# Windowed attention: two steps of the loop handled as one unit on three engines

### Which function is being tuned?

```python
neigh = gather(feats, inds)                                  # ten neighbours in each of four orders
gf = concat([broadcast(center), neigh - center], -1)
x16 = stacked(gf)[..., perm].astype(float16)                 # 10 x (heads * 32) for every point
scores = einsum('bihd,bjhd->bhij', qh, qh) / sqrt(32)
attn = softmax(scores, -1)
out = einsum('bhij,bjhd->bihd', attn, qh) @ W_lin.T + b_lin
h = lrelu(instance_norm(einsum('oc,bnkc->bonk', W_conv, out), (2, 3))).max(-1)
```

### What does the change do?

The loop runs over 22 pairs of steps a pass (the last one a single step). VectorE, ScalarE and GpSimd handle a pair with one instruction where there were two, over tiles twice as wide; the scores of a pair lie in two neighbouring PSUM banks, and so do the transposes. TensorE's matmuls are as many and as large as before. The difference, the exponentials and the weights share one buffer, written in place, of three slots. Scores, transposes, transposed weights and output sums now have one buffer for a pair each, where each step had one of two. The sum and the reciprocal of a pair come at the end of its own unit on VectorE and `normalise` follows in the same unit on GpSimd; two pieces of preparation follow each unit. The stages of a pair lag by one and two pairs.

```diff
+PAIRS = (STEPS + 1) // 2
-        bank = [ctx.enter_context(nc.psum_tensor(f"bank{i}", [128, 512], F32)) for i in range(8)]
+        banks = ctx.enter_context(nc.psum_tensor("banks", [128, 8, 512], F32))
+        bank = [banks[:, i, :] for i in range(8)]
-        dif = sb("dif", [128, 2, BH * COLS], F32)
-        ex = sb("ex", [128, 2, BH * COLS], F32)
-        at = sb("at", [128, 2, BH * COLS], F32)
+        soft = sb("soft", [128, 3, 2, BH * COLS], F32)
...
+        def subs(t):
+            return min(2, STEPS - 2 * t)
...
-                    plan.setdefault(7 + j, []).append(lambda j=j: prepare(p + 1, j))
+                    plan.setdefault(3 + j // 2, []).append(lambda j=j: prepare(p + 1, j))
-                    plan.setdefault(11 + 2 * j, []).append(lambda j=j: after(0, j))
+                    plan.setdefault(5 + j, []).append(lambda j=j: after(0, j))
...
             # GpSimd
+            def normalise(p, t):
+                s, n = PAIRS * p + t, subs(t)
                 pool.wait_ge(S["r_ready"], s + 1)
-                freed(pool, s, "aT_psum")
-                g.tensor_tensor(by_head(at[0:ROWS, k, :]), by_head(ex[0:ROWS, k, :]),
-                                spread(heads(rs[0:ROWS, k, :]), SPAN), ALU.mult).then_inc(S["a_ready"], 1)
+                v = by_head(soft[0:ROWS, s % 3, 0:n, :])
+                g.tensor_tensor(v, v, spread(heads(rs[0:ROWS, s % 2, 0:n, :]), SPAN), ALU.mult).then_inc(S["a_ready"], 1)
-            def step(p, t, k):
-                if t + 1 >= STEPS:
-                    if t + 1 == STEPS and p + 1 < len(PASSES):
-                        form_x(p + 1, 0, 1 - k)
-                else:
-                    form_x(p, t + 1, 1 - k)
-                behind(normalise, p, t - 1, 1 - k)
+            def step(p, t):
+                if t + 1 < PAIRS:
+                    form_x(p, t + 1)
+                elif p + 1 < len(PASSES):
+                    form_x(p + 1, 0)
+                normalise(p, t)
...
             # TensorE
+            def scores(p, t):
-                freed(pe, s, "d_ready")
+                freed(pe, s, "d_ready", 1)
+                for a in range(subs(t)):
...
-            def step(p, t, k):
-                behind(scores, p, t, k)
-                behind(turn, p, t - 2, k)
-                behind(products, p, t - 3, 1 - k)
+            def step(p, t):
+                behind(scores, p, t)
+                behind(products, p, t - 2)
+                behind(turn, p, t - 1)
...
             # VectorE
-            def step(p, t, k):
-                behind(exp_sum, p, t - 1, 1 - k)
-                behind(score_max, p, t, k)
-                behind(exp_factor, p, t - 1, 1 - k)
-                behind(output_add, p, t - 4, k)
-                behind(score_dif, p, t, k)
-                behind(output_stats, p, t - 4, k)
-                behind(output_max, p, t - 4, k)
+            def step(p, t):
+                behind(score_max, p, t)
+                behind(score_dif, p, t)
+                behind(output_add, p, t - 2)
+                behind(output_stats, p, t - 2)
+                behind(output_max, p, t - 2)
+                behind(exp_sum, p, t)
+                behind(exp_factor, p, t)
```

More of the change, by code:

```diff
@@ L146, in build @@
         fT = sb("fT", [128, 2, 512], F16)
-        bst = sb("bst", [128, 2, STEPS, 6], F32)
+        bst = sb("bst", [128, 2, PAIRS, 6], F32)
         mv = sb("mv", [128, 2, 2], F32)
@@ L153, in build @@
         lst = sb("lst", [128, 6], F32)
-        xq = sb("xq", [128, 2, (BH - 1) * ROWS + 128], F16)
-        dif = sb("dif", [128, 2, BH * COLS], F32)
+        XW = 2 * ROWS
+        xq = sb("xq", [128, 2, (BH - 1) * XW + ROWS + 128], F16)
+        soft = sb("soft", [128, 3, 2, BH * COLS], F32)
         mx = sb("mx", [128, 2, BH * HEADS], F32)
-        ex = sb("ex", [128, 2, BH * COLS], F32)
         sm = sb("sm", [128, 2, BH * HEADS], F32)
-        rs = sb("rs", [128, 2, BH * HEADS], F32)
-        at = sb("at", [128, 2, BH * COLS], F32)
+        rs = sb("rs", [128, 2, 2, BH * HEADS], F32)
         atT = sb("atT", [COLS, 2, BH * ROWS], F32)
-        wlin = [at[0:64, l, 0:256] for l in range(2)]
+        wlin = [soft[0:64, 2, l, 0:256] for l in range(2)]
         wconvT = [atT[0:64, l, 0:128] for l in range(2)]
-        val = sb("val", [COLS, SLOTS, BH * 64], F32)
-        ys = sb("ys", [128, 2, 2 * ROWS], F32)
+        val = sb("val", [COLS, 2, 2, BH * 64], F32)
+        ys = sb("ys", [128, 4 * ROWS], F32)
         SET = 2 * BH * HEADS * SW + 2 * BH * SW + 2 * BH * NPAD
@@ L284, in pipeline, with behind @@
         def pipeline(eng, p, step, lag, inserts):
-            for t in range(STEPS + (lag if p == len(PASSES) - 1 else 0)):
-                step(p, t, (p + t) % 2)
-                if t < STEPS:
+            for t in range(PAIRS + (lag if p == len(PASSES) - 1 else 0)):
+                step(p, t)
+                if t < PAIRS:
                     for work in inserts.get(t, ()):
                         work()
-        def behind(stage, p, t, k):
-            if 0 <= t < STEPS:
-                stage(p, t, k)
+        def behind(stage, p, t):
+            if 0 <= t < PAIRS:
+                stage(p, t)
             elif t < 0 < p:
-                stage(p - 1, STEPS + t, k)
+                stage(p - 1, PAIRS + t)
+        def subs(t):
+            return min(2, STEPS - 2 * t)
         def features_ready(eng, u, l):
@@ L310, in past @@
             if q >= 2:
-                eng.wait_ge(S[name], each * STEPS * (q - 1))
+                eng.wait_ge(S[name], each * PAIRS * (q - 1))
         H0 = CMP - 2 * B
         Z_BEFORE = [0, 1, 2, 4, 6]
-        ROOT_AT, FINISH_AT = 4, 5
+        VARIANCE_AT, ROOT_AT, FINISH_AT = 1, 1, 2
         PREP = 33
@@ L476, in window_in @@
                         sp.wait_ge(S[f"unit_out{i}"], 16 * ((UNITS_BEFORE[p + 1] + 1 - i) // 2))
-                freed(sp, s, "y_psum", SLOTS)
-                sp.dma_start(val[:, s % SLOTS, 0:w], value_dram[p][:, G * t:G * t + SPAN, :])\
-                    .then_inc(S[f"value_in{s % SLOTS}"], 16)
+                freed(sp, s, "y_psum")
+                for a in range(subs(t)):
+                    first = G * (2 * t + a)
+                    sp.dma_start(val[:, s % 2, a, 0:w], value_dram[p][:, first:first + SPAN, :])\
+                        .then_inc(S[f"value_in{s % 2}"], 16)
             def ffn_weights(k):
@@ L503, in _ @@
             for p in range(len(PASSES)):
-                for t in range(STEPS):
+                for t in range(PAIRS):
                     window_in(p, t)
                     if p + 1 < len(PASSES):
[L507 to L512, removed]
+                        for i in range(4):
+                            if 4 <= t < 8:
+                                replica_in(p + 1, 4 * (t - 4) + i)
+                            if 15 <= t < 19:
+                                heads_in(p + 1, 4 * (t - 15) + i)
+                    elif t == 2:
                         attention_weights()
-                    elif 6 <= t < 14:
-                        ffn_weights(t - 6)
+                    elif 3 <= t < 11:
+                        ffn_weights(t - 3)
             for u in range(HALVES):
@@ L572, in _, with form_x @@
                 g.memset(Frep[k][:, :, N:NPAD], 0.0).then_inc(S["zeroed"], 1)
-            def form_x(p, t, k):
-                s = STEPS * p + t
+            def form_x(p, t):
+                s = PAIRS * p + t
                 sx, fr = Sx[p % 2], Frep[p % 2]
@@ L581, in form_x @@
                     pool.wait_ge(S["sorted_sb"], 3 * BH * (p + 1))
[L582 to L585, removed]
+                n = G * subs(t)
+                src = window(sx[:, 0, :], 2 * G * t, [[SW, BH], [1, n], [1, K]])
+                cen = window(fr[:, 0, :], 2 * G * t, [[NPAD, BH], [1, n], [0, K]])
+                out = xq[:, s % 2, 0:BH * XW].rearrange("p (b n i) -> p b n i", b=BH, i=K)
+                ins = g.tensor_tensor(out[:, :, 0:n, :], src, cen, ALU.subtract)
                 if t == 0:
@@ L628, in binding @@
                     g.tensor_tensor(wb, sgn, wb, ALU.add).then_inc(S["bound"], 1)
-            form_x(0, 0, 0)
+            form_x(0, 0)
             for p in range(len(PASSES)):
@@ L635, in _ @@
                         for i in range(5):
-                            spare[6 + 5 * a + i] = [lambda a=a, i=i: binding(a, i)]
-                pipeline(pool, p, step, 1, spare)
+                            spare.setdefault(4 + (5 * a + i) // 2, []).append(lambda a=a, i=i: binding(a, i))
+                pipeline(pool, p, step, 0, spare)
         @block.scalar
@@ L793, in _, with exponentials, factors @@
                 prepare(0, j)
-            def exponentials(p, t, k):
-                s = STEPS * p + t
+            def exponentials(p, t):
+                s, n = PAIRS * p + t, subs(t)
                 act.wait_ge(S["d_ready"], s + 1)
[L797 to L803, removed]
-                act.wait_ge(S["aT_psum"], s + 1)
```

(109 more changed lines are left out.)

70 lines of the change are left out of this document (27 added, 43 removed).

### Where does the old version spend its time?

One profiled execution on the slowest core, in us unless ns is written; L12 is line 12 of the kernel. 1 busy time (PEld: TensorE's weight loads), 2 busy tenths in 40 slices (PEclk: granted clock), 3 DMA queues, 4 the chain that ended last, 5 costly groups with the idle time before them and its releaser, 6 DMA issues.

```text
span 719.3 us, 15599 instructions
## 1 busy us (share of the span) xinstructions
PE 534.8 (74%) x5088; PEld 331.9 (46%) x5088; DVE 614.4 (85%) x1946; ACT 334.2 (46%) x723; POOL 384.9 (54%) x458
## 2 busy tenths in 40 slices
PE   2777635477967776886778877778876888987877
PEld 2533210253534544443455553445654545665655
DVE  7486799269999889999987899999989969989852
ACT  6499566243553545432355453334544334344341
POOL 9400791154445677443565854446665889755200
PEclk9999887578578999777799889789998575777888
DMA  3101422231100440110035112101633410110000
GB/s 76 20 1 32 156 59 59 52 87 47 37 14 14 87 73 21 43 42 13 11 70 140 40 47 56 33 21 42 151 88 121 142 55 25 35 30 29 12 0 30
DMA packets 41511, 37.96 MB, mean 53 GB/s; under 512 B 7520, under 2 KB 35240, under 8 KB 41408
## 3 DMA queue, kind: packets, MB, share of 16 engines
q1 hardware_dynamic: 31084, 29.87, 16.9%
q10 hardware_dynamic: 9504, 7.03, 3.3%
q0 software_dynamic: 848, 0.11, 0.2%
HBM read 21.35 MB, written 7.18 MB: 40 GB/s over the span
## 4 chain that ended last, share of the span: by engine, by line
DVE 37%; POOL 20%; issue 20%; PE 8%; DMA 7%; ACT 4%; SPq 2%; ACTq 1%; POOLq 0%; DVEq 0%
POOL xq L585 9%; DVE arena L1295 8%; POOL at L603 8%; DMA value_scratch<-cen 6%; DVE dif L1388 4%; DVE arena L1272 4%; DVE sm L1393 3%; DVE rs L1400 3%; DVE bst L1421 2%; DVE ys L1413 2%; PE bank L900 2%; DVE ymax L1426 2%; ACT ex L798 1%; ACTq L378 1%; PE bank L980 1%
## 5 line engine op out<-in xcount | busy, mean ns | idle before, releaser
L603 POOL TENSOR_TENSOR at<-ex,rs 120x336 f32<-120x336 f32 x172 | 130.5, 758 | 200.6 <-DVE rs L1400 200.6
L798 ACT ACTIVATE ex<-dif 120x336 f32<-120x336 f32 x172 | 83.1, 483 | 281.9 <-DVE dif L1388 276.3
L585 POOL TENSOR_TENSOR xq<-arena 128x480 f16<-128x480 f32 x172 | 177.9, 1034 | 33.8 <-ACT arena L676 20.7
L1050 PE MATMUL bank<-ident,at 120*84 120x120 f32 x688 | 126.6, 317 | 69.4 <-POOL at L603 68.3
L1062 PE MATMUL bank<-atT,val 84*32 84x120 f32 (+1 forms) x1376 | 108.1, 322 | 21.2 <-ACT atT L806 15.1
L1050 PEld LDWEIGHTS bank<-ident,at 120*84 120x84 f32 x688 | 77.0, 140 | 88.7 <-POOL at L603 87.5
L1382 DVE TENSOR_REDUCE mx<-bank 120x16 f32<-120x336 f32 x172 | 85.3, 496 | 27.1 <-PE bank L1040 27.1
L1393 DVE TENSOR_REDUCE sm<-ex 120x16 f32<-120x336 f32 x172 | 84.9, 494 | 23.5 <-ACT ex L798 23.3
L1040 PE MATMUL bank<-arena,xq 128*128 128x84 f16 x1376 | 99.3, 226 | 6.0 <-POOL xq L585 4.8
L1295 DVE TENSOR_SCALAR arena<-iota,ranks 128x512 f16<-128x512 f16 x256 | 102.1, 462 | 0.0
L1040 PEld LDWEIGHTS bank<-arena,xq 128*128 128x128 f16 x1376 | 87.7, 111 | 24.3 <-POOL xq L585 8.3
(11 more groups left out here) (194 smaller groups left out, 655.9 us busy)
## 6 DMA issues: line engine op xcount, KB each, us to landing
val<-value_scratch SPq DMA_DIRECT2D x86, 84.0 KB
arena<-split_scratch SPq DMA_DIRECT2D x8, 512.0 KB, 5.2
arena<-arena SPq DMA_DIRECT2D x56, 66.0 KB
val<-value_scratch SPq DMA_DIRECT2D x86, 42.0 KB
value_scratch<-fT ACTq DMA_DIRECT2D x11, 256.0 KB, 5.0
value_scratch<-cen ACTq DMA_DIRECT2D x11, 256.0 KB, 5.0
arena<-FX SPq DMA_DIRECT2D x32, 64.0 KB, 2.0
arena<-F SPq DMA_DIRECT2D x32, 64.0 KB, 2.5
```

What stands on the lines that cost most here:

```text
L585: ins = g.tensor_tensor(out, src, cen, ALU.subtract)
L603: g.tensor_tensor(by_head(at[0:ROWS, k, :]), by_head(ex[0:ROWS, k, :]), spread(heads(rs[0:ROWS, k, :]), SPAN), ALU.mult).then_inc(S["a_rea ...
L798: nc.scalar.activation(ex[0:ROWS, k, :], dif[0:ROWS, k, :], ACT.Exp, scale=HEAD_SCALE)\
L1050: ins = nc.tensor.transpose(bank[2 + k][0:COLS, ROWS * b:ROWS * b + ROWS], at[0:ROWS, k, COLS * b:COLS * b + COLS], ident[0:ROWS, 0:ROWS])
```

### How long did it take before?

| | |
|---|---|
| time, median of 3 | 723.59 us (723.44 to 724.45) |
| the profiled execution: its time, and its span | 721.13 us, 719.3 us |
| busy: PE, DVE, ACT, POOL | 534.8, 614.4, 334.2, 384.9 us |
| chain that ended last, by engine | DVE 37%, POOL 20%, issue 20%, PE 8%, DMA 7%, ACT 4% |
| DVE busy, window 291 to 354 us (one-hots) | 63.00 of 63.00 us |
| DVE busy, window 251 to 271 us (no one-hots) | 18.11 of 20.00 us |
| PE busy and clock, window 612 to 672 us (last pass) | 50.48 of 60.00 us, 0.77 |
| L603 POOL `normalise` (120x336), mean of one | 758 ns |
| L585 POOL `form_x` (128x480), mean of one | 1034 ns |
| L1382, L1388, L1393 DVE (120x336), mean of one | 496, 491, 494 ns |
| L1050 PE transposes, L1040 PE scores, busy in all | 126.6, 99.3 us |

### What was predicted before the run?

VectorE was taken to set the pace, with a score-buffer loop binding merged pairs and one-hots blocked by GpSimd. The sum was 723.6 - 7 + 5 + 45, about 766 us; range 714 to 783.

### Did it help?

Slower: a run takes 8.9% more time than it did.

The changed kernel takes 788.37 us (median of 4, 785.33 to 790.61) against 723.52 us: the ratio is 1.0893, with a 95% interval of 1.0853 to 1.0933. The execution that was profiled took 789.0 us with a span of 786.8 us, 67.5 us more than the span of before.

What follows compares the result with a forecast made beforehand.

Steps and rivals of the forecast that it cites:

- The one-hots, forecast at some +45 us in 24 pairs: In pairs with one-hots, VectorE's one-hots wait for normalise and form_x: 1.5 to 2.5 us a pair, some +45 us.
- 5.7 less 3.7 less 0.6: Pairs with one-hots: 5.7 us for the blocked stretch, 3.7 for two steps before, 0.6 saved elsewhere in l=0.
- 0.6 us saved in each of these pairs elsewhere: Pairs with one-hots, outside the blocked stretch: 0.6 us saved in l=0, less in l=1.
- some 70 ns of fixed cost an instruction: VectorE: merging saves this on each instruction, against new direct waits; estimated 3.75 us a pair.
- -7 and +5 us in the pairs without one-hots: Pairs without one-hots: 0.35 us saved in 20 pairs, -7; 0.2 lost in 23 pairs with 64 channels, +5.
- the loop over normalise, transposes and scores: One score buffer for a pair makes this loop bind, 4.2 us from one reciprocal to the scores after next; some 4.0 us a pair.
- The lower clock of TensorE: Passes with 64 channels: at this clock the loop costs 0.2 us in each of 23 pairs, +5 us.
- Nothing for all else: Rest of the kernel: shorter aggregates and longer ends of passes cancel, with no further term in the sum.
- The other side, some 710 us if VectorE's stream of one-hots kept GpSimd out: Pairs with one-hots: GpSimd waits until the one-hots are through, 6.9 instead of 7.5 us a pair; faster 0.25.

### Why was the prediction right on the side and too small?

The main cause of the measured slowdown is that the new order on VectorE puts the sum and the reciprocal right ahead of the one-hots, the matrices that VectorE prepares for the next pass. The reciprocal releases GpSimd's normalise, form_x follows, and the one-hots, which VectorE has to finish before the next maximum, wait for both. Moving only the one-hots ahead of the sum took the changed kernel from 788.4 to 736.0 us, against 723.5 before; moving only the sum and the reciprocal to the end of the step made the kernel before, with nothing merged, lose 37.0 us in the stretches with one-hots, where the whole change loses 39.6. The other 25.0 us, which took the time out of the forecast's range, lie in pairs that the forecast put at nothing.

- **The one-hots, forecast at some +45 us in 24 pairs, measured at +39.6.** The mechanism was right. In a pair, two one-hots ran before form_x took its turn and six after it, as forecast. The stretch was 4.75 us and not 5.7: normalise and form_x were estimated at 1.44 and 2.0 us from the narrow instructions and took 1.32 and 1.93, the six behind them took 1.38 us in place of 1.74, and the one-hots let in between cost less than their full length. The forecast's own terms, 5.7 less 3.7 less 0.6, give 1.4 us a pair with 32 channels and not the 1.5 to 2.5 that it went on with. Most pairs lost 1.14 us with 32 channels (8.62 against 7.48) and 1.95 with 64 (9.43 against 7.48), and one pair in each pass lost 3.1 to 3.9, as it also waits 1.9 us for scores. In the trace a one-hot that meets form_x lasts up to 1.97 us where a median one lasts 0.34, and form_x then lasts 1.93 where it takes 1.88 alone: the one that comes second waits for nearly the whole of the first. The Trainium skill, page "SBUF — State Buffer", section "SBUF: two separate sides", says that GpSimd and an operation of VectorE that is in a mode with two ports, or has two inputs in SBUF while GpSimd reads SBUF, exclude each other at a shared pair of ports: whichever starts first holds the pair for its whole instruction, and the other is blocked. The trace agrees by these numbers; no view here shows the mode in which the one-hots ran.
- **0.6 us saved in each of these pairs elsewhere: not there.** Two steps' worth of VectorE's attention work took 2 x 1.91 = 3.82 us before, from the sum to the one-hots; the merged unit takes 3.86, from the maximum to the one-hots. The forecast counted some 70 ns of fixed cost an instruction as saved and took less than it should for the waits of one operation on the one before it. Before, one or two unrelated operations stood between most such pairs and could hide that wait; no run tests this by itself. The two errors, one-hots too dear and the rest too cheap, partly cancelled.
- **-7 and +5 us in the pairs without one-hots: near, for the plain pairs.** The forecast was that the loop over normalise, transposes and scores would set these pairs at 4.0 us with 32 channels, and cost a little more with 64. Plain pairs took 4.14 us on the mean, against 4.34 for two steps, and 4.68 to 5.00 with 64 channels, against 4.67; the last pass, which has no one-hots, moved by 0.3 us. The lower clock of TensorE that the forecast gave as its reason with 64 channels was there in one of the two passes only: the granted clock before was 0.89 from 410 to 530 us and 0.69 from 540 to 668, and 0.82 with 32 channels.
- **Nothing for all else: the step that failed.** The forecast let shorter aggregates and longer ends of passes cancel, and it had no term for the pairs that prepare value tiles for the next pass, which it treated like plain ones. The first three passes lost 25.0 us there.
  - The ends of these passes cost 10.6 us, all in the last unit, and another 2.3 us came behind the last maximum, while the aggregates' records got only 3.6 us shorter (9.3 to 5.7). The last unit is a single step, but its end waits for the first scores of the next pass, and GpSimd's and TensorE's share of that is a whole pair's: normalise, form_x, five edge operations and the scores, one after the other, make 5.9 us at the end of the second pass and 5.3 at the end of the third, where a step took 2.2 and 2.3. The last three units together took 17.3 to 18.5 us in all four kernels with pairs that were run, 6.7 before, and 8.7 with the new order in single steps, so the order alone does not make it. This too is read from the chain, and no run takes it apart.
  - The pairs with value tiles cost 14.6 us. In those, TensorE does two tiles ahead of the next scores, the second waits for ScalarE's copy of the tile two before it, and that stands behind the exponentials of the same pair. The trace shows such a pair at 5.77 us even with the wait for the stores removed, where two steps took 4.35. This is argued from the chain.
  - What the runs showed is what it is not. With one bank for scores in the kernel before the time was 726.3 us against 725.3; with the stores' wait gone the difference in these stretches fell only from 25.0 to 20.7 us. TensorE's clock is a small part at most: with the one-hots moved, the granted clock of the changed kernel was 0.823, against 0.824 before (0.88 to 0.91 against 0.95 and 0.96 where the value tiles are), and the stretches outside the one-hots still took 21.6 us more. The order has a part in the tile pairs: with the sum and the reciprocal last, the kernel before lost 26.5 us in the same stretches, 6.4 of them at the value tiles, with TensorE waiting for normalise. How the 14.6 us split between that order, the single buffers and the two tiles a pair stays open.
- **The other side, some 710 us if VectorE's stream of one-hots kept GpSimd out, did not happen:** normalise got in behind the first one-hot, 0.16 us after it began.

So the forecast of 766 us had two thirds of the loss, and its range, which ended at 783 us, left out the pairs with value tiles and the ends of the passes. That its term for the one-hots came so near is in part luck, since the saving of 0.6 us a pair was not there and the one-hots themselves were set too dear.

### What carries over to other kernels?

Before work is moved on one engine, list what its last instruction releases on another engine, and what the first engine does next. Here form_x beside VectorE's one-hots cost 36.6 us in 24 pairs, some 1.5 us of its 1.88 each time, and the loss of these stretches was gone when both GpSimd operations ran beside the maximum, the difference and the work on the output instead (174.8 us against 185.0 before). Merging two steps into one wide instruction saves only what was not hidden already: here it saved VectorE nothing, 3.86 us a pair against 3.82. And look at the units that are not like the others, the ends of passes and the steps that carry extra work: here they cost 25.0 us where the plain pairs gained a little. The trace's chain suggests why, though no run took it apart: with one buffer and two pieces of preparation at a time, work that ran beside the next step's input comes ahead of it.

### What did the runs show of the hardware?

- The length of a VectorE record holds its wait for GpSimd: nothing appears as idle time. In the changed kernel VectorE is busy 69.99 of 72.70 us in a stretch with one-hots, and yet 16 us of such a stretch went when the one-hots were moved (72.7 to 56.7 us). A full engine in the profile may be one that is held up.
- One PSUM bank for scores in place of two costs next to nothing here, 726.3 against 725.3 us, though scores and difference can then no longer overlap.
- VectorE's merged maximum takes 0.83 us at 672 elements a partition. At 336 it took 0.50 us in its record, but the next instruction, which did not need it, started 0.41 us after it; behind the wide one the difference, which needs it, started 0.88 us after it. Two of the narrow ones were no dearer than the wide one.
